# A perceiver block on one core: the mixer's inputs prepared in the attention's last step, its norms on ScalarE, its scan in three units

## The chip, the cores and the metric

The kernel runs on one core of a Trainium2 chip. The metric is device time in microseconds (us); runs of one kernel are compared by their median. The engines are TensorE (PE in the profile, its weight loads PEld), VectorE (DVE), ScalarE (ACT), GpSimd (POOL) and SyncE (SP, which here only starts DMAs). Each engine has its own in-order queue of instructions; between engines the order is kept by semaphores, written by hand.

## The reference, cut to what matters

```python
def _layernorm(x, eps=1e-05): return (x - mean(x)) / sqrt(var(x) + eps)

def xattn(xq, xkv):                      # xq (16, 64, 512), xkv (16, 1601, 512), 16 heads of 32
    q = (xq @ Wq.T).reshape(B, SQ, 16, 32)
    kv = (xkv @ Wkv.T).reshape(B, SKV, 2, 16, 32)
    att = softmax(einsum('bxhd,byhd->bhxy', q, k) * 32 ** -0.5)
    return einsum('bhxy,byhd->bxhd', att, v).reshape(B, SQ, 512) @ Wout.T + bout

def mixer(x):                            # x: the layer norm of the residual stream
    xn = x * rsqrt(mean(square(x)) + 1.19e-07)
    M = (xn @ W_m.T).reshape(B, T, 128, 2, 2)
    M = M / maximum(sqrt(sum(square(M))), 1e-6)
    S = prefix product of M over T (64 tokens)
    h = (S @ v_vec).reshape(B, T, 256)
    return x + out_scale * (h @ W_proj.T)

x = x + xattn(_layernorm(x), context)
x = x + mixer(_layernorm(x))
x = x + experts(_layernorm(x))           # top-1 routing to 8 experts with a capacity
```

There are 16 x 64 = 1024 query tokens (`NT`), that is 8 tiles of 128 (`TT`).

## The kernel before, in words

The program is four blocks one after the other: `setup`, `attention`, `mixer` and `experts`. A block begins when all engines have ended the one before.

**Attention.** It goes through 33 steps of four periods. In a period PE projects keys and values of one chunk of the context for half of the heads of a batch, and does one pair of heads of the half-batch before (`gp`, 0 to 127): scores, turning the probabilities, and the mixture `av_ps`. The order inside a period is written out by hand in `PE_STEPS`, `ACT_STEPS` and `DVE_STEPS`. A context tile is turned by PE ("turn"), keys and values are projected, and each of these fills one of three banks `proj` (`BANKS = 3`); ACT copies the high half out (L580, L585, L591), DVE subtracts and writes the low half (L653, L658, L664). The fill number n waits for the low half of fill n - 3:

```python
            def bank_of(n):
                if n >= BANKS:
                    pe.wait_ge(low_done, n - BANKS + 1)
```

How many turns fall into a period is in `TURNS`: in two steps (eight periods) 0, 2, 2, 2 and 3, 2, 2, 0. Every batch (eight pairs) therefore repeats the same eight periods; the steps 1 to 30 have them, 15 times over. `products` (L609) copies the mixture of a pair out of PSUM to `av` on ACT, between `exp` 0 and `exp` 1 of the next pair; POOL adds its two halves into `o` (L406); SP stores `o` and the inverse denominators of each batch (L339, L343). The last four pairs (`LATE`) have no projections left, and ACT and DVE set their pace.

**Mixer.** SP loads W_out, o and the inverse denominators, the bias, x, W_m and more (L844 to L866). PE turns W_out and W_m. Then a loop over the tiles: POOL adds the two parts of `ob` (`osum`, L880) and the bias to `x2` (L884); DVE multiplies by the inverse denominators (`on`, L1086); PE projects (L949); DVE adds to `x2` (L1141), takes the statistics, and, when POOL has the power -1/2 (L900), normalises to `lnw` (L1153); ACT squares (L1041) and scales to `xnb` (L1059); POOL adds the residual (L906); PE turns `xnb` and multiplies by W_m (L959) two and three steps behind; ACT squares the matrices and DVE sums and, for every two tiles, takes the inverse norms and writes `mats` (L1104 to L1119). The scan of the 2x2 matrices (L822 to L837: `step`, `mats`, `turn`, `start`, `far`, `hs`) is done in two halves of eight batches, the first on POOL, the second on DVE. Then PE projects the states (L968), DVE adds them to `x2` (L1125), normalises (L1131), and PE turns the tokens and makes the router's logits (L977).

## Time and profile before

| | us |
|---|---|
| median of 3 runs | 2391.29 (2388.94 to 2392.73) |
| the profiled execution, its own time | 2389.42 |
| its span in the profile | 2387.7 |

| engine | busy us | share of the span | instructions |
|---|---|---|---|
| PE | 2249.3 | 94% | 16124 |
| PEld | 2177.3 | 91% | 16124 |
| DVE | 1303.1 | 55% | 2655 |
| ACT | 1179.5 | 49% | 3158 |
| POOL | 545.1 | 23% | 1417 |

Busy time is an average over the four blocks, which have different limits. In the rows further down, `x512` is a count, `<-` in brackets names what ended the idle time in front of an instruction, and PEclk is the granted clock of TensorE as a share of full speed (1.00 is 2.4 GHz, 0.50 is 1.2 GHz).

### The profile page before, as it was taken

The page shows a single profiled execution, that of the slowest core. Times are in us where ns is not written, and L with a number is a line of the kernel's source. Part 1 is how long each engine was busy: PE and PEld are TensorE (multiplying, and loading weights), DVE is VectorE, ACT ScalarE, POOL GpSimd, SP SyncE. Part 2 cuts the span into 40 slices and gives each one's busy share as a digit, 9 for nine tenths or more (in the row PEclk, how much of TensorE's full clock was granted, in tenths as well). Part 3 has the DMA queues.
Part 4 walks back from the last instruction along what each step waited for, and adds up shares of the span by engine and source line. Part 5 has one row for each costly group of instructions (what it writes and reads, how often), then busy time and mean ns, then how long its engine had stood idle before and what let it go on. Part 6 is the DMA issues. An engine that isn't in the chain of part 4 may idle for free. (4 is left out here: it accounts for less than half of the span.)

```text
span 2387.7 us, 41352 instructions
## 1 busy us (share of the span) xinstructions
PE 2249.3 (94%) x16124; PEld 2177.3 (91%) x16124; DVE 1303.1 (55%) x2655; ACT 1179.5 (49%) x3158; POOL 545.1 (23%) x1417
## 2 busy tenths in 40 slices
PE   7999999999999999999999999999999584599995
PEld 6999999999999999999999999999999353599995
DVE  5566666666666666665666566656665378200002
ACT  2465666566555666566655665556555330111110
POOL 2122222222222222222222222222222156100001
PEclk9999999999999999999999999999999896799998
DMA  5111111111011102011111111111100430477673
GB/s 212 43 41 25 45 30 37 30 36 39 28 39 28 43 27 48 25 41 34 41 26 41 31 40 30 36 34 32 39 14 8 141 124 0 144 248 258 240 261 101
DMA packets 96913, 163.49 MB, mean 68 GB/s; under 512 B 14912, under 2 KB 25664, under 8 KB 96592
## 3 DMA queue, kind: packets, MB, share of 16 engines
q1 hardware_dynamic: 90576, 149.83, 20.0%
q0 software_dynamic: 6144, 11.02, 2.1%
q8 instruction: 129, 2.11, 0.4%
q14 instruction: 64, 0.52, 0.1%
HBM read 145.02 MB, written 15.79 MB: 67 GB/s over the span
## 5 line engine op out<-in xcount | busy, mean ns | idle before, releaser
L658 DVE TENSOR_TENSOR k<-proj,k 64x384 fp32r<-64x384 f32 (+1 forms) x512 | 293.2, 573 | 394.2 <-ACT k L585 390.7
L430 PE MATMUL proj<-wkv_hi,cT_hi 128*128 128x256 f32 (+1 forms) x1664 | 490.4, 295 | 0.0
L431 PE MATMUL proj<-wkv_lo,cT_hi 128*128 128x256 f32 (+1 forms) x1664 | 469.6, 282 | 0.0
L432 PE MATMUL proj<-wkv_hi,cT_lo 128*128 128x256 f32 (+1 forms) x1664 | 469.5, 282 | 0.0
L430 PE MATMUL proj<-cT_hi,wkv_hi 128*128 128x384 f32 (+1 forms) x1024 | 369.8, 361 | 0.6 <-DVE cT_lo L653 0.5
L598 ACT ACTIVATE e<-s_ps,neg_max 128x384 f32<-128x384 f32 (+1 forms) x512 | 301.2, 591 | 109.7 <-DVE neg_max L672 105.8
L432 PE MATMUL proj<-cT_hi,wkv_lo 128*128 128x384 f32 (+1 forms) x1024 | 353.1, 345 | 0.0
L431 PE MATMUL proj<-cT_lo,wkv_hi 128*128 128x384 f32 (+1 forms) x1024 | 351.6, 343 | 0.0
L406 POOL TENSOR_TENSOR o<-av 128x64 f32<-128x64 f32 x128 | 40.9, 320 | 1309.2 <-ACT av L609 1280.4
L430 PEld LDWEIGHTS proj<-wkv_hi,cT_hi 128*128 128x128 f32 (+1 forms) x1664 | 311.2, 187 | 0.6 <-DVE cT_lo L653 0.6
L431 PEld LDWEIGHTS proj<-wkv_lo,cT_hi 128*128 128x128 f32 (+1 forms) x1664 | 311.5, 187 | 0.0
L432 PEld LDWEIGHTS proj<-wkv_hi,cT_lo 128*128 128x128 f32 (+1 forms) x1664 | 310.6, 187 | 0.0
L591 ACT ACTIVATE v<-proj 128x512 fp32r<-128x512 f32 (+2 forms) x288 | 134.0, 477 | 320.3 <-PE proj L432 320.3
L677 DVE TENSOR_TENSOR e<-s_ps,e 128x384 fp32r<-128x384 f32 x620 | 286.9, 496 | 5.0
L585 ACT ACTIVATE k<-proj 64x384 fp32r<-64x384 f32 (+1 forms) x512 | 254.1, 496 | 29.2 <-PE proj L432 24.3
L580 ACT ACTIVATE cT_hi<-proj 128x512 fp32r<-128x512 f32 (+1 forms) x208 | 121.4, 584 | 276.7 <-PE proj L425 274.3
L669 DVE TENSOR_REDUCE mx<-s_ps 128x1 f32<-128x384 f32 (+1 forms) x512 | 256.9, 562 | 0.0
L664 DVE TENSOR_TENSOR v<-proj,v 128x512 fp32r<-128x512 f32 (+2 forms) x288 | 153.2, 541 | 181.0 <-ACT v L591 181.0
L615 ACT ACTIVATE e<-s_ps 128x384 fp32r<-128x384 f32 x620 | 248.1, 445 | 3.0
L483 PE MATMUL s_ps<-ident,e 128*128 128x128 f32 x1612 | 236.3, 272 | 0.8 <-ACT e L598 0.8
L497 PEld LDWEIGHTS av_ps<-e,v 128*128 128x128 f32 (+1 forms) x1664 | 213.1, 188 | 5.5 <-DVE e L677 1.5
L497 PE MATMUL av_ps<-e,v 128*128 128x256 f32 (+1 forms) x1664 | 217.1, 280 | 0.7 <-DVE e L677 0.5
(180 smaller groups left out, 3550.7 us busy)
## 6 DMA issues: line engine op xcount, KB each, us to landing
w<-in_L_ffn_W_dram SPq DMA_DIRECT2D x64, 1024.0 KB, 7.8
ring<-in_ctx_dram SPq DMA_DIRECT2D x192, 256.0 KB
q<-q_dram POOLq DMA_DIRECT2D x128, 32.0 KB, 3.0
o_dram<-o SPq DMA_DIRECT2D x64, 64.0 KB, 1.7
ob<-o_dram SPq DMA_DIRECT2D x16, 256.0 KB, 4.0
disp<-zeros SPq DMA_DIRECT2D x1, 2560.0 KB, 16.3
xin<-disp SPq DMA_DIRECT2D x8, 320.0 KB, 7.1
eout<-y POOLq DMA_DIRECT2D x8, 320.0 KB, 3.1
```

What stands on the lines that cost most here:

```text
L430: pe.matmul(out, w_hi, m_hi, start=first, stop=False)
L431: pe.matmul(out, w_hi, m_lo, start=False, stop=False)
L432: return pe.matmul(out, w_lo, m_hi, start=False, stop=last)
L483: mm = pe.transpose(probs_bank(gp, u)[0:n, k * P:(k + 1) * P], e[:, i * P:i * P + n], ident[:, :])
L497: mm = pe.matmul(av_ps[:, 0:256], v2[0:n, i, 2 * p:2 * p + 2, :, :].rearrange("t h s d -> t (h s d)"), e2[0:n, i, :, :, :].rearrange("t h ...
L585: ins = act.activation(keys_to(s, i, k, sub, 0), keys_out(s, i, k, sub), ACT.Copy)
L598: act.activation(e[:, S_AT[j]:S_AT[j] + SBN[j]], s_ps[:, j, 0:SBN[j]], ACT.Exp, bias=neg_max[:, gp % 2:gp % 2 + 1], accum_out=den4[:, b % ...
L615: ins = act.activation(probs_to(u, k, n, 0), probs_out(gp, u, k, n), ACT.Copy)
L658: ins = dve.tensor_tensor(keys_to(s, i, k, sub, 1), keys_out(s, i, k, sub), keys_to(s, i, k, sub, 0).bitcast(F32), ALU.subtract)
L664: ins = dve.tensor_tensor(values_to(s, i, k, t, 1), values_out(s, i, k, x, t), values_to(s, i, k, t, 0).bitcast(F32), ALU.subtract)
L669: dve.tensor_reduce(mx[:, gp % 2, j:j + 1], s_ps[:, j, 0:SBN[j]], AX.X, ALU.max).then_inc(mx_done, 1)
L677: ins = dve.tensor_tensor(probs_to(u, k, n, 1), probs_out(gp, u, k, n), probs_to(u, k, n, 0).bitcast(F32), ALU.subtract)
```

## The change

- A new class `Early` holds `x2`, `t_all`, `ob`, `db` and both turned weights in memory that the attention has done with. When all projections are filled, SP loads x, W_out, W_m and the first two tiles' o and inverse denominators; the bias comes just ahead. In the last pairs POOL adds the bias to `x2`; after the last mixture PE turns W_out and W_m, ACT and DVE copy them out in turn. The mixer begins with `on`.
- The two parts of a pair's mixture are added in the attention. For that ACT copies them in four instructions of 32 rows instead of two of 64, and POOL adds twice. `o` is kept for a whole batch and stored with one DMA instead of four; `osum` and its loads go.
- In the mixer the normalisation `lnw` goes: ACT squares, scales and adds the residual straight from `x2`, with scale and bias per token (`move`, `more`, `move_n`) that DVE and POOL compute. `xnb` is turned one step behind its tile instead of two.
- The scan has three units: POOL does tiles 0 and 1 (a part of it inside the loop), then tiles 2 and 3; DVE does 4 to 7. The states' tokens are turned three tiles behind the projection instead of two, their normalisation is ACT's, and W_proj is turned after the loop.

```diff
+BIASED = {LATE: range(0, 2), LATE + 1: range(2, 5), LATE + 2: range(5, 8)}
+class Early:
+    def load_o(self, sp, g):
+        sp.dma_start(self.ob[:, g % 2, :, :], self.o_dram[2 * g:2 * g + 2, :, :].rearrange("b r f -> r b f")).then_inc(self.o_in[g % 2], 16)
+        for u in range(2):
+            for h in range(2):
+                r = (2 * u + h) * HD
+                src = self.inv_dram[2 * g:2 * g + 2, h, u, :, :].rearrange("b x k -> b (x k)").partition_broadcast(HD)
+                sp.dma_start(self.db[r:r + HD, g % 2, :, :], src).then_inc(self.o_in[g % 2], 16)
...
# attention, SP
-                for s in range(2):
-                    for h in range(2):
-                        r = (2 * h + s) * HD
-                        sp.dma_start(o_dram[b:b + 1, s, :, h, :, :].rearrange("a u d f -> d (a u) f"),
-                                     o[r:r + HD, :, :, :].rearrange("d u k x -> d u (k x)")).then_inc(o_out, 16)
+                sp.dma_start(o_dram[b, :, :], o[:, b % 2, :]).then_inc(o_out[b % 2], 16)
...
+            sp.dma_start(bias[:, :], early.bout.partition_broadcast(P)).then_inc(early.bias_in, 16)
+            sp.wait_ge(filled, len(USES))
+            early.load_x(sp, 0)
+            early.load_x(sp, 1)
+            early.load_wout(sp)
+            early.load_o(sp, 0)
+            early.load_wm(sp)
+            early.load_o(sp, 1)
             store(B - 1)
# attention, POOL
+                for g in BIASED.get(gp, ()):
+                    pool.wait_ge(early.bias_in, 16)
+                    pool.wait_ge(early.x_in[g // (TT // 2)], 16)
+                    pool.tensor_tensor(early.x2[:, g, :], early.x2[:, g, :], bias[:, :], ALU.add).then_inc(xb_done, 1)
+                    pool.wait_ge(xb_done, g + 1)
                 pool.wait_ge(av_read, gp + 1)
-                pool.tensor_tensor(o[:, p % 2, p // 2, :], av[:, gp % 2, 0, :], av[:, gp % 2, 1, :], ALU.add).then_inc(o_done, 1)
+                rows = slice(64 * (p % 2), 64 * (p % 2) + 64)
+                pool.tensor_tensor(av[rows, 0, :, :], av[rows, 0, :, :], av[rows, 1, :, :], ALU.add).then_inc(s_added, 1)
+                pool.wait_ge(s_added, gp + 1)
+                pool.tensor_tensor(o[rows, b % 2, p // 2 * SQ:p // 2 * SQ + SQ], av[rows, 0, 0, :], av[rows, 0, 1, :], ALU.add).then_inc(o_done, 1)
# attention, PE, behind the last mixture
+            for n in range(2 * DC):
+                if n >= SBANKS:
+                    pe.wait_ge(pre_dve if n % 2 else pre_act, (n - SBANKS) // 2 + 1)
+                for c, piece in enumerate(early.pieces(n)):
+                    mm = pe.transpose(s_ps[:, n % SBANKS, c * P:(c + 1) * P], piece, ident[:, :])
+                mm.then_inc(pre_turned, 1)
# attention, ACT
-                for ab in range(2):
-                    rows = slice(64 * ab, 64 * ab + 64)
-                    src = av_ps[rows, P * ab:P * ab + P].rearrange("r (s x) -> r s x", s=2)
-                    ins = act.activation(av[rows, gp % 2, :, :], src, ACT.Copy)
+                for h in range(2):
+                    for part in range(2):
+                        rows = slice(64 * h + 32 * part, 64 * h + 32 * part + 32)
+                        to = slice(64 * (gp % 2) + 32 * h, 64 * (gp % 2) + 32 * h + 32)
+                        ins = act.activation(av[to, part, :, :], av_ps[rows, P * h:P * h + P].rearrange("r (s x) -> r s x", s=2), ACT.Copy)
                 ins.then_inc(av_read, 1)
# mixer, the scan's two new functions (before: one, scan, with n a half)
+        def runs(engine, link, way, n, units, steps):
+            for t in steps:
+                for j in range(2):
+                    ins = engine.tensor_tensor(step[:, way, j, :, :, 0:units * UR], left, right, ALU.mult)
+                link(ins)
+                link(engine.tensor_tensor(m[:, :, :, :, t], step[:, way, 0, ...], step[:, way, 1, ...], ALU.add))
+        def states(engine, link, way, n, units):
+            for r in range(1, RUNS):
+                for j in range(2):
+                    ins = engine.tensor_tensor(turn2[:, way, j, :, 0:units * UB], last[:, :, j, :, r - 1, RUN - 1], before, ALU.mult)
+                link(ins)
+                link(engine.tensor_tensor(start[:, :, batches, r], turn2[:, way, 0, ...], turn2[:, way, 1, ...], ALU.add))
+            # far (two products) and hs (their sum, then_inc h_done[n])
# mixer, POOL
+            for g in range(TT):
+                first(g)
+                second(g)
+                if g == 5:
+                    pool.wait_ge(mats_done, NORM_T)
+                    runs(pool, link, 0, 0, 1, [1, 2])
+                if g == 6:
+                    runs(pool, link, 0, 0, 1, [3, 4])
+            runs(pool, link, 0, 0, 1, [5, 6, 7])
+            states(pool, link, 0, 0, 1)
+            pool.wait_ge(mats_done, 2 * NORM_T)
+            runs(pool, link, 0, 1, 1, range(1, RUN))
+            states(pool, link, 0, 1, 1)
# mixer, ACT, per tile g
+                    act.activation(sq[:, :], x2[:, g, :], ACT.Square, bias=move[:, g, 1:2], scale=move[:, g, 0:1], accum_out=ss[:, g:g + 1]).then_inc(ss_done, 1)
+                    act.activation(xnb[:, g % 2, :], x2[:, g, :], ACT.Identity, bias=move_n[:, g, 1:2], scale=move_n[:, g, 0:1]).then_inc(xn_done, 1)
+                    act.activation(x2[:, g, :], x2[:, g, :], ACT.Identity, bias=move[:, g, 1:2], scale=more[:, g:g + 1]).then_inc(res_done, 1)
# mixer, DVE, per step g: the new order
+                x2 sum, statistics, square_sums(g - 3), norm_top, move and more, over_sums(g + 1), mean_square(g),
+                norm_inverse, move_n, over_norms
+            runs(dve, link, 1, 2, 2, range(1, RUN))
+            states(dve, link, 1, 2, 2)
```

## Rows read from the trace of the kernel before

**Rows 1.** Windows by stage: length; busy PE, PEld, DVE, ACT, POOL; PEclk; DMA.

```profile
53.70:1844.70 1791.00, 1790.10 (x13084) 1763.16 (x13085) 1112.61 (x2273) 1062.42 (x2861) 429.12 (x1262) 1.00 0.13 34
1882.40:1896.90 14.50, 7.28 (x20) 4.51 (x21) 1.07 (x1) 2.39 (x4) 3.48 (x8) 0.50 0.95 285
1896.90:1964.60 67.70, 53.63 (x269) 35.00 (x267) 47.53 (x75) 20.55 (x40) 32.56 (x33) 0.95 0.54 169
1964.60:1992.70 28.10, 14.07 (x104) 13.69 (x104) 19.36 (x26) 5.65 (x11) 25.32 (x32) 0.75 0.00 1
1992.70:2018.50 25.80, 6.02 (x8) 2.37 (x8) 24.77 (x47) 0.00 (x0) 14.57 (x18) 0.57 0.00 0
2018.50:2044.10 25.60, 23.59 (x120) 15.82 (x120) 17.43 (x42) 6.06 (x9) 6.01 (x8) 0.90 0.00 1
```

**Rows 2.** ACT's groups by shape, 130 to 1840 us: busy us, mean ns, idle before.

```profile
L615 ACT ACTIVATE e<-s_ps 128x384 fp32r<-128x384 f32 x486 | 224.6, 488 | 3.0
L609 ACT ACTIVATE av<-av_ps 64x128 f32<-64x128 f32 x242 | 64.4, 266 | 1.4
```

**Rows 3.** Timeline of ACT in one period with three turns: start, us, instruction.

```profile
494.60 0.55 ACT L609 ACTIVATE av<-av_ps 64x128 f32<-64x128 f32 x2
495.17 0.58 ACT L598 ACTIVATE e<-s_ps,neg_max 128x384 f32<-128x384 f32 x1
496.30 0.97 ACT L585 ACTIVATE k<-proj 64x384 fp32r<-64x384 f32 x2
```

**Rows 4.** Timeline of DVE and PEld, three periods: low half, then the waiting load.

```profile
498.46 0.69 DVE L653 TENSOR_TENSOR cT_lo<-proj,cT_hi 128x512 fp32r<-128x512 f32 x1
499.29 0.19 PEld L430 LDWEIGHTS proj<-wkv_hi,cT_hi 128*128 128x128 f32 x1
...
511.53 1.12 DVE L658 TENSOR_TENSOR k<-proj,k 64x384 fp32r<-64x384 f32 x2 [2.43 <-ACT k L585]
513.09 0.19 PEld L430 LDWEIGHTS proj<-wkv_hi,cT_hi 128*128 128x128 f32 x1
...
525.32 1.12 DVE L658 TENSOR_TENSOR k<-proj,k 64x384 fp32r<-64x384 f32 x2 [2.43 <-ACT k L585]
526.75 0.19 PEld L430 LDWEIGHTS proj<-wkv_hi,cT_hi 128*128 128x128 f32 x1
```

**Rows 5.** Timeline, the last mixture: a weight load that waited for DVE.

```profile
1873.66 0.75 DVE L677 TENSOR_TENSOR e<-proj,e 128x384 fp32r<-128x384 f32 x2 [0.46 <-ACT e L615]
...
1874.47 0.53 PEld L497 LDWEIGHTS av_ps<-e,v 128*128 128x128 f32 x4 [0.67 <-DVE e L677]
```

**Rows 6.** Timeline, the attention's end and the mixer's first instruction.

```profile
1875.97 0.32 POOL L406 TENSOR_TENSOR o<-av 128x64 f32<-128x64 f32 x1 [5.32 <-ACT av L609]
1876.31 1.73 SPq L339 DMA_DIRECT2D o_dram<-o  x4
1878.09 1.23 SPq L343 DMA_DIRECT2D inv_dram<-inv_den  x2
1882.44 0.40 SPq L856 DMA_DIRECT2D wout<-in_L_xattn_Wout_dram  x1
```

**Rows 7.** Timeline, the mixer's first tile: DVE, PE, DVE.

```profile
1892.17 1.07 DVE L1086 TENSOR_TENSOR on<-osum,db 128x512 f32<-128x512 f32 x1 [17.42 <-POOL osum L880]
...
1893.39 5.39 PE L949 MATMUL op<-woutT,on 128*128 128x512 f32 x8 [1.37 <-DVE on L1086]
...
1901.81 0.68 DVE L1141 TENSOR_TENSOR x<-op,x 128x512 f32<-128x512 f32 x1
```

**Rows 8.** Timeline of PE: the matrices of tiles 6 and 7.

```profile
1975.72 7.31 PE L959 MATMUL mp<-mxnT,wmT 128*128 128x128 f32 x64
```

**Rows 9.** Timeline of DVE in its half of the scan.

```profile
2000.29 1.18 DVE L822 TENSOR_TENSOR step<-mats 128x256 f32<-128x256 f32 x2
2001.50 2.27 DVE L824 TENSOR_TENSOR mats<-step 128x256 f32<-128x256 f32 x1
2003.81 4.83 DVE L822 TENSOR_TENSOR step<-mats 128x256 f32<-128x256 f32 x2
```

More of the change, by code:

```diff
@@ L647, in _ @@
             products(ALL_PAIRS - 1)
+            for n in range(0, 2 * DC, 2):
+                act.wait_ge(pre_turned, n + 1)
+                act.activation(early.turned_to(n), s_ps[:, n % SBANKS, :], ACT.Copy).then_inc(pre_act, 1)
         @block.vector
@@ L714, in _ @@
             denominators(B - 1)
+            for n in range(1, 2 * DC, 2):
+                dve.wait_ge(pre_turned, n + 1)
+                dve.tensor_copy(early.turned_to(n), s_ps[:, n % SBANKS, :]).then_inc(pre_dve, 1)
 KJ = 4
@@ L728, with mixer @@
 RUNS = SQ // RUN
-HB = B // 2
-HR = HB * RUNS
 NORM_T = 2
-def mixer(nc, ident, x2, t_all, back, pmax, kept, x, Wout, bout, W_m, v_vec, W_proj, out_scale, Wr, o_dram, inv_dram, disp, weights):
+UNIT = NORM_T * P
+UNITS = NT // UNIT
+UB = B // UNITS
+UR = UB * RUNS
+def mixer(nc, ident, early, x2, t_all, back, pmax, kept, v_vec, W_proj, out_scale, Wr, disp, weights):
     with ExitStack() as ctx:
@@ L765, in mixer @@
         inv = sb("inv", [P, HALF])
-        step = sb("step", [P, 2, 2, 2, 2, HR])
-        start = sb("start", [P, 2, 2, HB, RUNS])
-        turn2 = sb("turn2", [P, 2, 2, 2, HB])
-        far = sb("far", [P, 2, 2, 2, HALF])
+        step = sb("step", [P, 2, 2, 2, 2, 2 * UR])
+        start = sb("start", [P, 2, B, RUNS])
+        turn2 = sb("turn2", [P, 2, 2, 2, 2 * UB])
+        far = sb("far", [P, 2, 2, 2, 2 * UNIT])
         hs = sb("hs", [P, 2, NT])
@@ L812, in norm_at @@
             return slice(at, at + NORM_T * P)
-        def scan(engine, link, n):
-            m = mats[:, :, n * HALF:(n + 1) * HALF].rearrange("p (i j) (r t) -> p i j r t", i=2, t=RUN)
-            engine.wait_ge(mats_done, HT * (n + 1))
-            for t in range(1, RUN):
+        def runs(engine, link, way, n, units, steps):
+            at = slice(n * UNIT, (n + units) * UNIT)
+            m = mats[:, :, at].rearrange("p (i j) (r t) -> p i j r t", i=2, t=RUN)
+            for t in steps:
@@ L819, in scan @@
                 for j in range(2):
-                    left = m[:, :, j, :, t].unsqueeze(2).to_broadcast([P, 2, 2, HR])
-                    right = m[:, j, :, :, t - 1].unsqueeze(1).to_broadcast([P, 2, 2, HR])
-                    ins = engine.tensor_tensor(step[:, n, j, :, :, :], left, right, ALU.mult)
+                    left = m[:, :, j, :, t].unsqueeze(2).to_broadcast([P, 2, 2, units * UR])
+                    right = m[:, j, :, :, t - 1].unsqueeze(1).to_broadcast([P, 2, 2, units * UR])
@@ L831, in scan @@
                 link(ins)
[L832 removed]
+                link(engine.tensor_tensor(start[:, :, batches, r], turn2[:, way, 0, :, 0:units * UB], turn2[:, way, 1, :, 0:units * UB], ALU.add))
             for j in range(2):
[L834 to L835 removed]
+                first = start[:, j, batches, :].rearrange("p b r -> p (b r)").unsqueeze(1).unsqueeze(3).to_broadcast([P, 2, units * UR, RUN])
@@ L971, in logits @@
             def logits(k):
-                pe.wait_ge(emptied, NPREP + TT + k + 1)
+                pe.wait_ge(emptied, T0 + k + 1)
                 if k == 0:
@@ L1159, in _ @@
                     dve.wait_ge(small_in, 32)
-                    for n in range(2):
-                        dve.tensor_copy(start[:, n, :, :, 0], vv[:, :].unsqueeze(2).to_broadcast([P, 2, HB])).then_inc(started, 1)
-                if g >= NORM_T + 2 and g % NORM_T == 0 and g < TT + 2:
-                    over_norms(g // NORM_T - 2)
-            over_norms(TT // NORM_T - 1)
-            scan(dve, link, 1)
+                    dve.tensor_copy(start[:, :, :, 0], vv[:, :].unsqueeze(2).to_broadcast([P, 2, B])).then_inc(started, 1)
+            dve.wait_ge(mats_done, 4 * NORM_T)
+            dve.wait_ge(started, 1)
+            runs(dve, link, 1, 2, 2, range(1, RUN))
+            states(dve, link, 1, 2, 2)
             for g in range(TT + 1):
```

323 lines of the change are left out of this document (157 added, 166 removed).

## The prediction

> **What bounds the kernel now.** I read the busy time by stage first [rows 1]. In the long attention stage, 53.7 to 1844.7 us, TensorE (PE) is busy 1790.1 of 1791.0 us: it has no waits there, so nothing that other engines save in that stage counts, and any wait that is added to PE counts in full. ACT is busy 1062 of the 1791 us and DVE 1113, so both have room on average, but an average says nothing of when their work is due. The mixer is the other kind of stage: from the first block instruction at 1882.4 us [rows 6] to 2044.1 us it lasts 161.7 us, of which PE is busy 104.6 (sum of the five stage rows of it), and in its four parts the limit changes: inputs (to 1896.9), the loop over eight token tiles (to 1964.6, where the last tile's `x2` sum ends), the norms of the last matrices (to 1992.7), the scan on DVE (to 2018.5), the states' projection (to 2044.1). What follows, routing and the experts, isn't changed; I take it as it is. The chain of waits starts only at 2064.7, so it doesn't show this; the timeline of each engine does.
>
> The change therefore has two sides: it takes work out of the mixer's 161.7 us, and it puts instructions into the attention, where PE has no slack of its own. I price both.
>
> **Attention: the products' copies.** `products` copied `av_ps` with two instructions of 64 rows; it now needs four of 32 rows. One of 64x128 takes 266 ns [rows 2]. How long one of 32 rows takes, the trace doesn't show. An instruction's length here goes by its columns: 128x384 takes 488 ns [rows 2], and 64x384 takes 0.97 us for two [rows 3], 485 ns each. So I price a 32-row copy at 266 ns; the lower bound is half of that, 133 ns, if rows did count. The two copies fill the slot from 494.60 to 495.17 us between `exp` 0 and `exp` 1 [rows 3]; four are 0.54 us longer. Queued behind them on ACT without a gap are `exp` 1, `exp` 2, the high half of the keys (starting 496.30), and the next turn; DVE subtracts the low halves right behind that. Who waits for those: PE fills three `proj` banks in turn, and each fill waits until DVE has emptied the bank three fills earlier.
>
> The Trainium skill, VectorE: DVE Perf Modes (the section on the TRN2 errata), gives a ScalarE copy out of PSUM as 172 cycles plus its columns at 1.2 GHz whatever its rows, 250 ns here, an estimate 16 ns under the 266 of the row. By it the added time is 0.50 us and the stall below 15.5 instead of 18.5 us; I go by the row.
>
> So the question is how late DVE may be. In the period with three turns DVE ends the turn's low half at 499.15 (498.46 + 0.69) and PE loads the weights that need the bank at 499.29: slack 0.14 [rows 4]. In a period with two turns the keys' low half ends at 512.65 and PE loads at 513.09: 0.44. In another it is 526.44 to 526.75: 0.31. From DVE's end to a load that waited for it takes 0.06 us (1874.41 to 1874.47) [rows 5]. The stall is 0.54 + 0.06 less the slack: 0.46, 0.16, 0.29. Eight periods make two steps, and they repeat: one of the three-turn kind, three at 0.44 (one shown, I take the two of the other step as the same), one at 0.31, one two-turn period whose chunk is the long one (its 450 columns give PE more to do first, counted as nothing), and two without turns (their fills come much later). That is 0.46 + 3 x 0.16 + 0.29 = 1.23 us in each two steps, 15 times over: **+18.5 us**. PE's delay doesn't repair itself, since ACT and DVE wait for PE at the start of the next period and the slack is then the same again. Bounds: with 133 ns a copy nothing is added, 0; with the same slack in the long-chunk period and 0.1 us more for refilling PE's pipe after each of 75 to 90 stalls, 28.
>
> **Attention's last four pairs.** There the chain is neg_max, `exp`, `products`, `high`, back to neg_max, and ACT runs from `exp` 0 to the last `high` without a pause, so everything behind the copies is on it. Four steps and the last `products` give 5 x 0.54 = **+2.7 us**. The eight bias additions on POOL (128x512) run while POOL only waits for `av`, and the loads were issued once the last bank was filled; I cost them at nothing. If a load is later than the pair that waits behind it, the adds are 1.3 us each at the end, 10 at most.
>
> **The end of the block.** POOL's one addition of 0.32 us at 1875.97 [rows 6] becomes two, of 64x128 and 64x64, with a wait between: **+0.5** (0 to 0.8). The store is one DMA instead of four, so SP's issues go from 1.73 + 1.23 us to about 0.43 + 1.23: **-1.3**. PE's eight turns of weights and their eight copies start when the last product is done and end within some 3 us, less than the 6.15 us between the last addition's end and the mixer's first instruction; hidden by the stores' landing.
>
> **Mixer, inputs.** Now the first `on` runs at 1892.17 after 17.42 us idle, and the first `x2` sum ends at 1902.49 [rows 7], 20.05 us after the block starts. With the inputs there, `on` (1.07) can run at once, then the eight matmuls, 5.39 us as now [rows 7], at the granted 0.50 of that stretch [rows 1] (that is 1.2 GHz), then the sum, 0.68, and some 0.3 of semaphores: 7.4. **-12.6** (-14 to -10).
>
> **Mixer, loop.** From the first sum's end to the last's it takes 62.1 us, seven steps of 8.9. PE's matmuls stay; it is busy 53.6 us of this stage [rows 1], so at PE's pace alone a step would take under 7.7. POOL loses `osum`, the bias and the residual; DVE loses a 128x512 normalisation and gains three small ones; ACT gains a residual. But `on` moves behind the statistics of the tile ahead, and on every second tile DVE's reciprocal and two products now stand ahead of the scale that `xnb` waits for, with the other norms behind it as before. I take the two as equal: **0** (-8, PE's pace, to +4).
>
> **Mixer, last norms.** 28.1 us now [rows 1]: the matrices of tiles 6 and 7 start at 1975.72 [rows 8], 11.1 us after the last sum, since a tile's turn came two steps behind its sum. Now it is one step: they start when tile 7 has gone through statistics, two powers, square, `xnb` and its turn. I estimate 5.5 us for that chain (4 to 8): **-5.6** (-7 to -3).
>
> **Scan.** DVE's share is as large as before (two units, four tiles). It took 25.8 us, of which about 5.3 was waiting: while POOL ran `far` and `hs`, a pair of DVE's products took 4.83 us instead of 1.18, and a single sum 2.27, some 1.7 more than half such a pair [rows 9]. POOL now has two units one after the other, and they run beside the whole of DVE's scan; the losses stay about the same, a little more: **+0.7** (-4 to +10).
>
> The Trainium skill, SBUF — State Buffer, section SBUF: two separate sides, says that a GpSimd instruction and a DVE one with two SBUF inputs exclude each other for the whole instruction. The pair of 4.83 us agrees with that. By it DVE's scan would lose all of POOL's second unit, some 8 us more, an estimate: 2401 us.
>
> **States.** Still three small groups of PE work a tile, 25.6 us of which PE is busy 23.6 [rows 1]; a longer lag can't shorten it: **+0.4** (-3 to +3).
>
> **Sum**, from the profiled execution's own 2389.4 us (span 2387.7; the median of the runs is 2391.3, 0.1% higher): attention +18.5 + 2.7 + 0.5 - 1.3 = +20.4; mixer -12.6 - 5.6 + 0.7 + 0.4 = -17.1; 2389.4 + 3.3 = **2392.7 us**, 0.14% above. A change of under 0.2% (4.8 us) can't be told from none.
>
> **The rivals.**
> A, the attention hides the copies. If a copy of 32 rows is half as long, or the bank waits are reached with more room than the loads show, the 18.5 go: 2374. For it: ACT is idle 40% of the stage. Against: no row shows an instruction that is shorter for fewer rows. It decides once the added time is under 0.2 us a pair. Chance 0.22.
> B, stalls as forecast, but the mixer gives some 25 us, because the loop, freed of POOL, runs at PE's pace, the -8 above: 2385. Against: the norms' chain on DVE stays. Chance 0.13.
> C, slower: POOL becomes the bound of the scan. `project_states` 2 waits for POOL's second unit. Two half-wide units pay every instruction's fixed part twice, and the second runs beside DVE's scan; with the loss that DVE had beside `far` and `hs`, 5.3 us, once more, and some 3 us of POOL's own behind it, 8 us: 2401. Against: most of POOL's first unit is done before DVE's scan starts. It decides when POOL's second unit ends after DVE's `hs`. Chance 0.20.
> The forecast has 0.45, with a range of its own of 2385 to 2402.
>
> **The numbers.** Faster by over 0.2%: A's 0.22, half of B, 0.02 of the forecast: 0.30. Within: 0.26 of the forecast, half of B: 0.33. Slower: C and 0.17 of the forecast: 0.37. The range leaves out half of A and the upper end of C: 2376 to 2405.
>
> **What would show it.** Right: in the attention stage PE idle before the values' first load, released by DVE's `k` or `cT_lo`, near 1.2 us in eight pairs, and the mixer starting some 20 us later; first `x2` sum 7 us after the block starts. Wrong in the first step: that stage still 1791 us long. C: PE's `op<-wpT,hs` released by POOL's `hs`. What makes the whole wrong most easily is the size of the slack: 0.1 us in it is 7 us in the sum.

## The result, and the profile after

The changed kernel takes **2410.64 us** (median of 4 runs, 2407.32 to 2410.99), the kernel before 2392.01 in the runs beside it: a ratio of 1.0077 (95% interval 1.0060 to 1.0095), 0.77% slower, and above the forecast's range of 2376 to 2405. The profiled execution is 2410.53 us (span 2408.8), against 2389.42 (2387.7).

The same stages as in [rows 1], cut at the same landmarks:

```profile
55.80:1872.80 1817.00, 1810.52 (x13085) 1765.58 (x13086) 1110.89 (x2273) 1130.31 (x3107) 484.08 (x1384) 1.00 0.12 33
1913.60:1920.90 7.30, 5.39 (x8) 2.09 (x8) 1.76 (x2) 0.00 (x0) 1.19 (x6) 0.77 0.56 148
1920.90:1981.90 61.00, 49.96 (x256) 33.47 (x257) 38.69 (x88) 26.12 (x43) 14.39 (x26) 0.97 0.34 113
1981.90:2006.90 25.00, 18.79 (x106) 15.58 (x105) 17.44 (x28) 6.54 (x12) 19.92 (x46) 0.80 0.00 1
2006.90:2032.40 25.50, 0.61 (x2) 0.00 (x0) 24.47 (x47) 0.00 (x0) 18.93 (x35) 0.57 0.00 0
2032.40:2063.40 31.00, 27.84 (x120) 19.82 (x120) 14.67 (x41) 11.77 (x17) 4.38 (x8) 0.78 0.00 1
```

The attention stage was 1791.0 us with PE busy in 1790.1 of it; now it is 1817.0 with 1810.5. The mixer's first sum ends 7.3 us after the block starts, not 20; the last stage is 31.0 us long, not 25.6. By terms, each from a landmark of the two traces to the next (TensorE's first keys fill and last fill, its last product of `av`, DVE's first and eighth `x2` sum, its first `step`, its `hs`, the copied logits):

| term | forecast | measured, us |
|---|---|---|
| start, up to the first keys fill | 0 | 53.6 to 55.8: +2.2 |
| attention's copies | +18.5 | 1790.95 to 1816.70: +25.8 |
| last four pairs | +2.7 | 30.4 to 33.7: +3.3 |
| block end and mixer's inputs | -0.8 - 12.6 | 27.6 to 14.7: -12.9 |
| mixer's loop | 0 | 62.1 to 61.0: -1.1 |
| last norms | -5.6 | 28.2 to 25.0: -3.2 |
| scan | +0.7 | 25.8 to 25.5: -0.3 |
| states | +0.4 | 25.5 to 31.0: +5.5 |
| routing and experts | 0 | 343.6 to 345.3: +1.7 |
| sum | +3.3 | +21.1 |

**The attention.** Where DVE's low half ended ahead of the waiting load [rows 4], the load now waits for it, here 0.05 and 0.06 us behind the end (507.64 to 507.69, 535.71 to 535.77); before, the same group of loads had 0.6 us of idle time in the span, and now has 19.0. Most of the added 26 us stands in the weight loads: PEld was not busy for 27.8 us of the stage and now is for 51.4, while PE's own busy time grew by 20.4 us with the same products.

```profile
506.95 0.69 DVE L733 TENSOR_TENSOR cT_lo<-proj,cT_hi 128x512 fp32r<-128x512 f32 x1
507.69 0.19 PEld L497 LDWEIGHTS proj<-wkv_hi,cT_hi 128*128 128x128 f32 x1 [0.24 <-DVE cT_lo L733]
...
534.59 1.12 DVE L738 TENSOR_TENSOR k<-proj,k 64x384 fp32r<-64x384 f32 x2 [3.13 <-ACT k L661]
535.77 0.19 PEld L497 LDWEIGHTS proj<-wkv_hi,cT_hi 128*128 128x128 f32 x1 [0.42 <-DVE k L738]
```

```profile
L497 PEld LDWEIGHTS proj<-wkv_hi,cT_hi 128*128 128x128 f32 (+1 forms) x1664 | 311.2, 187 | 19.0 <-DVE k L738 12.7
```

ACT's timeline around the copies ([rows 3] before), first a period whose copies are those of an odd pair, then an even one:

```profile
701.94 0.20 ACT L674 ACTIVATION_READ_ACCUMULATOR e<-s_ps,neg_max 128x1 f32 x1
702.17 1.10 ACT L686 ACTIVATE av<-av_ps 32x128 f32<-32x128 f32 x4
703.29 0.58 ACT L674 ACTIVATE e<-s_ps,neg_max 128x384 f32<-128x384 f32 x1
...
716.03 0.20 ACT L674 ACTIVATION_READ_ACCUMULATOR e<-s_ps,neg_max 128x1 f32 x1
716.12 1.10 ACT L686 ACTIVATE av<-av_ps 32x128 f32<-32x128 f32 x4
717.25 0.58 ACT L674 ACTIVATE e<-s_ps,neg_max 128x384 f32<-128x384 f32 x1
```

From the accumulator's end to the next `exp` it is 1.15 us (702.14 to 703.29) for the odd pair and 1.02 for the even one (716.23 to 717.25); it was 0.46 before for both. The copies themselves are equally long, 1.10 us. But in even pairs the first one starts 0.11 us before the accumulator's read ends, in odd pairs 0.02 to 0.03 us behind it. So the slot between the accumulator's end and the next `exp` grew by 0.55 us in half of the periods, as forecast, and by 0.69 in the other half.

**The mixer's start** ([rows 6, 7] before): two additions, one store and two, and then `on` at once.

```profile
1907.90 0.46 POOL L469 TENSOR_TENSOR av<-av 64x128 f32<-64x128 f32 x1 [6.34 <-ACT av L686]
1908.44 0.32 POOL L471 TENSOR_TENSOR o<-av 64x64 f32<-64x64 f32 x1
1908.78 0.34 SPq L384 DMA_DIRECT2D o_dram<-o  x1
1909.17 1.24 SPq L387 DMA_DIRECT2D inv_dram<-inv_den  x2
1913.61 0.40 SPq L924 DMA_DIRECT2D wp<-in_L_attn_W_proj_dram  x1
...
1913.65 1.07 DVE L1131 TENSOR_TENSOR on<-ob,db 128x512 f32<-128x512 f32 x1 [2.10 <-PEq L323]
```

**The last norms.** PE's timeline ([rows 8] before). The 64 products start 6.4 us behind the last sum instead of 11.1, but take 9.68 us, not 7.31: PE had waited 3.09 us and its turns behind the wait take 1.11 us for four, not 0.6 to 0.65 as where the granted clock is 1.00.

```profile
1987.43 1.11 PE L998 MATMUL tp<-ident,xnb 128*128 128x128 f32 x4 [3.09 <-ACT xnb L1094]
1988.34 9.68 PE L1016 MATMUL mp<-mxnT,wmT 128*128 128x128 f32 x64
```

**The states' tail.** ACT now normalises the tokens (L1113, 0.81 us), and the copy that the logits need (L1074) is queued behind it; PE waits 1.64 us, and then its granted clock falls:

```profile
2053.57 0.81 ACT L1113 ACTIVATE t_all<-x,move 128x512 f32<-128x512 f32 x1 [1.90 <-DVE move L1227]
2054.29 0.57 ACT L1074 ACTIVATE mxnT<-tp 128x512 f32<-128x512 f32 x1
2054.92 1.88 PE L1034 MATMUL mp<-wr,mxnT 128*128 128x8 f32 x8 [1.64 <-ACT mxnT L1074]
...
2059.99 3.42 PE L1034 MATMUL mp<-wr,mxnT 128*128 128x8 f32 x16
```

### The profile page after: what moved, and what is told of

The parts are those of the page before. It is cut to its first block and busy times, and to the rows that moved or that the text cites. A ratio compares the mean times of both kernels' runs of the same rounds, so it can differ in the third digit from the quotient of the medians.

```text
span 2408.8 us, 41736 instructions
## 1 busy us (share of the span) xinstructions
PE 2276.7 (95%) x16124; PEld 2189.1 (91%) x16124; DVE 1291.8 (54%) x2674; ACT 1262.8 (52%) x3426; POOL 589.8 (24%) x1574
## 3 DMA queue, kind: packets, MB, share of 16 engines
q1 hardware_dynamic: 85584, 145.63, 19.1%
## 5 line engine op out<-in xcount | busy, mean ns | idle before, releaser
L469 POOL TENSOR_TENSOR av<-av 64x128 f32<-64x128 f32 x128 | 57.9, 452 | 1261.5 <-ACT av L686 1171.2
```

## The experiments

Times are medians; ratios are to the kernel before, on the same chip, with 95% intervals. A stage is measured between the landmarks of the table above.

### The copies in the attention

**e1_moved**, the changed kernel with the copies at another place of ACT's order:

```
-ACT_STEPS = [("turn", 0), ("exp", 0), ("products", 0), ("exp", 1), ...
-             ... ("turn", 2), ("values", 0), ...
+ACT_STEPS = [("turn", 0), ("exp", 0), ("exp", 1), ...
+             ... ("turn", 2), ("products", 0), ("values", 0), ...
```

> The changed kernel with one edit: the step that copies the products stands behind the third turn instead of behind the first exponential, where ACT of the kernel before waits 1.0 to 1.5 us for the values' bank in each period. Theory (four copies delay the emptying of the keys' and the turn's banks, and PE waits for it): the 25.8 us of PE waits of the changed kernel go, 2410.6 - 25.8 = about 2385, 0.3% below the kernel before; PE idle ahead of the first values load, released by DVE, near 0 again. Rival (the four copies cost by their own time, or POOL's additional sum and wait do, wherever they stand): about 2410.

Measured: 2384.14 us, 0.9965 (0.9951 to 0.9979); 26.5 us less for a line of order, and faster than the kernel before. The attention stage by windows:

```profile
55.90:1846.70 1790.80, 1789.89 (x13082) 1762.90 (x13083) 1113.27 (x2273) 1133.20 (x3106) 484.40 (x1383) 1.00 0.12 33
```

ACT and POOL are as busy as in the changed kernel (1133 and 484 us), and PE waits no more. It was where the copies stood, not what they or POOL's second sum cost.

**e7_before_moved**, the same edit in the kernel before:

> The kernel before with its two copies moved behind the third turn, nothing else: a control. Theory (the kernel before has no stall of PE in the attention, so there is nothing for the move to win): 2392, within 0.2%, and the stage from the first keys' fill to the last fill 1791 us as before. Rival (the place is better in itself and part of the gain of the moved copies had nothing to do with the four): 2385 or less.

Measured: 2393.85 us, 1.0005 (0.9995 to 1.0015); stage 1790.9. The place is worth nothing where there is no stall.

**e2_four_copies**, four copies in the kernel before, to the same rows:

```
-                    rows = slice(64 * ab, 64 * ab + 64)
+                    for part in range(2):
+                        rows = slice(64 * ab + 32 * part, 64 * ab + 32 * part + 32)
```

> The kernel before with one edit: the two copies of 64 rows become four of 32 rows, to the same rows, nothing else. Theory (a copy's length goes by its columns and each pair's slot grows by 0.55 us): 1.23 us in each 8 periods, 15 times, and 2.7 in the last pairs: about 2392 + 21 = 2413; the 0.15 us more that odd pairs cost in the changed kernel is not seen, since no row is shifted. Rival A of the prediction (32 rows take half as long): 2392. Rival (the whole of 25.8 is due to the number of copies alone): 2392 + 25.8 + 2.7 = 2420.

Measured: 2415.51 us, 1.0092 (1.0075 to 1.0108). The stage:

```profile
55.80:1865.80 1810.00, 1808.62 (x13083) 1765.29 (x13084) 1111.88 (x2273) 1122.92 (x3106) 428.42 (x1261) 1.00 0.13 34
```

1810.0 us, **+19.1** where the forecast's slacks gave 18.5; its slots are 1.01 us in every period. Rival A falls, and so does the rival of 25.8. The forecast's slacks were right for the slot that it assumed, and one by one: from PE's first scores of a pair to those of the next (mean of 14 batches), five of the eight periods are longer than before by 0.46, 0.17, 0.29, 0.18 and 0.17 us, where the forecast had 0.46, 0.16, 0.29, 0.16 and 0.16. In the changed kernel the same five are longer by 0.61, 0.17, 0.45, 0.19 and 0.31: the first, third and fifth, whose copies are those of odd pairs, have some 0.15 us more.

**e3_odd_order**, odd pairs' copies in the opposite order:

```
-                for h in range(2):
-                    for part in range(2):
+                for h in ((1, 0) if gp % 2 else (0, 1)):
+                    for part in ((1, 0) if gp % 2 else (0, 1)):
```

> The changed kernel with one edit: in odd pairs the four copies run in the opposite order, so that the first one goes from rows 96 to 127 to the same rows, instead of from rows 0 to 31 to rows 64 to 95. Theory (a copy to other rows than it comes from does not overlap the read of the accumulator ahead of it, 0.024 us behind it instead of 0.11 us ahead of its end): the 0.14 us more in the slot of odd pairs goes, three periods in eight are 0.15 us shorter, 15 times: 2410.6 - 6.8 = about 2404. Rival (what counts is that the rows written don't begin at 0) and rival (the 0.15 us comes from elsewhere): about 2410.6, with the slot of odd pairs at 1.155 us as before.

Measured: 2409.59 us, 1.0069 (1.0052 to 1.0085), and odd slots still of 1.15 us. A first copy from rows 96 to 127 to the same rows doesn't overlap either, so a shift of rows is not the cause; this run leaves both rivals standing.

**e5_rows_0**, odd pairs to rows 0 to 63 as well:

```
...
-                        to = slice(64 * (gp % 2) + 32 * h, 64 * (gp % 2) + 32 * h + 32)
-                        ins = act.activation(av[to, part, :, :], ...
+                        to = slice(32 * h, 32 * h + 32)
+                        ins = act.activation(av[to, gp % 2, part, :, :], ...
```

> The changed kernel with one edit: the four copies of every pair, odd ones too, go to rows 0 to 63 of a buffer that has two places side by side, and POOL's second sum moves the odd pairs' result to rows 64 to 127. Theory (an instruction of ACT starts 0.11 us before the end of the one ahead of it only where the rows that it reads and writes begin where those of that one begin; the order of the copies could not show it, since rows 96 to 127 begin elsewhere too): the slot of odd pairs falls from 1.155 to 1.01 us, the attention stage from 1816.7 to 1849 wouldn't do: it falls by 3 x 0.15 x 15 = 6.8 to about 1810, which the four copies to unshifted rows gave, and the time to about 2404. Rival (the 0.15 us of odd pairs comes from POOL's second sum or from a semaphore): slot and time as in the changed kernel, 2410.

Measured: 2400.51 us, 1.0035 (1.0021 to 1.0050). An odd pair's slot in ACT's timeline:

```profile
699.08 0.20 ACT L674 ACTIVATION_READ_ACCUMULATOR e<-s_ps,neg_max 128x1 f32 x1
699.17 1.10 ACT L686 ACTIVATE av<-av_ps 32x128 f32<-32x128 f32 x4
700.29 0.58 ACT L674 ACTIVATE e<-s_ps,neg_max 128x384 f32<-128x384 f32 x1
```

1.01 us (699.28 to 700.29), though POOL still does its second sum: the 0.14 us come from where the odd pairs' copies go. The last instruction of the last fill starts at 1865.64 us, in the changed kernel at 1872.48, 6.8 us earlier; 0.85 of this lies ahead of PE's first scores (96.02 against 96.87), so the edit gave back 6.0 of the 6.8 that were worked out. The span fell by 10.0, of which 0.9 lie in the mixer and 2.0 in routing and the experts (343.3 us, close to the kernel before).

The **start** (+2.2) is no work of the change: the first keys fill comes at 53.1 (e5_rows_0) to 55.9 us (e1_moved) in kernels of either kind, and at 55.8 in e2_four_copies, whose start is that of the kernel before.

### The mixer

**e13_after_on_ahead**, the changed kernel with the product for the next tile ahead of this tile's sum again:

```
             for g in range(TT + 3):
+                if g + 1 < TT:
+                    over_sums(g + 1)
                 if g < TT:
                     dve.wait_ge(proj_done, g + 1)
...
-                if g + 1 < TT:
-                    over_sums(g + 1)
                 if g < TT:
                     mean_square(g)
```

> The changed kernel with one edit: in the mixer's loop the product with the denominators for the next tile stands ahead of this tile's sum on DVE, as in the kernel before; everything else as in the changed kernel. Theory (its place behind the statistics makes PE wait, and the price of 0 for the loop held only because this loss and PE's own gain cancel): the loop from the first to the last sum falls from 61.0 to about 55, and the time to 2402 to 2405. Rival (the 8.5 us that this edit won beside the moved copies came with a low granted clock in that kernel's first two tiles): a loop of 59 to 61 us, 2408 to 2411.

Measured: 2400.75 us, 1.0037 (1.0024 to 1.0050). Its loop:

```profile
1920.60:1977.10 56.50, 46.78 (x250) 31.79 (x249) 37.71 (x88) 25.82 (x43) 15.34 (x26) 0.99 0.34 115
```

56.5 us instead of 61.0. In the changed kernel `on` followed the sum and its statistics, and PE waited 3.40 us for it:

```profile
1929.48 0.69 DVE L1186 TENSOR_TENSOR x<-op,x 128x512 f32<-128x512 f32 x1 [3.40 <-PE op L1007]
...
1932.15 1.07 DVE L1131 TENSOR_TENSOR on<-ob,db 128x512 f32<-128x512 f32 x1
1933.27 3.70 PE L1007 MATMUL op<-woutT,on 128*128 128x512 f32 x8 [3.40 <-DVE on L1131]
```

So the forecast's 0 was two terms that nearly cancel: -5.6 for the work that left the loop, and +4.5 for the new place of `on`. The time fell by 9.9 us, more than the loop: the last norms took 22.8 us instead of 25.0 (the 64 products 7.31) and the states 28.3 instead of 31.0, though neither's code changed, and that is not shown to be this edit's doing.

**e4_lag_2**, the changed kernel with the shorter lag alone, ACT still normalising:

```
-            for g in range(TT + 4):
+            for g in range(TT + 3):
...
-                if 3 <= g < TT + 3:
-                    k = g - 3
+                if 2 <= g < TT + 2:
+                    k = g - 2
...
-                    logits(g - 4)
+                    logits(g - 3)
```

> The changed kernel with one edit: in the states' projection the turn of a tile's tokens stands two tiles behind its projection instead of three, the logits three instead of four, ACT's copies in step; the normalisation stays on ACT. Theory (the longer lag leaves four turns and sixteen products behind the last projection, and PE runs them at a granted 0.50): the stretch from DVE's states to the copied logits falls from 31.0 us by 2.5 for the lag, and by some 2 more if the granted clock stays at 1.0 to the end: 2406 to 2408. Rival (the normalisation on ACT with its three small steps on DVE and POOL sets the pace): 31 us, 2410.6.

**e15_lag_3_dve**, the normalisation on DVE alone, with the long lag:

```
-                    act.activation(t_all[:, g, :], x2[:, g, :], ACT.Identity, bias=move[:, g, 1:2], scale=move[:, g, 0:1])...
...
-                    dve.tensor_scalar(move[:, k, 1:2], mv[:, k, 0:1], move[:, k, 0:1], -1.0, ALU.mult, ALU.mult)...
+                    dve.tensor_scalar(t_all[:, k, :], x2[:, k, :], mv[:, k, 0:1], move[:, k, 0:1], ALU.subtract, ALU.mult)...
```

> The changed kernel with one edit: the last normalisation by one DVE instruction as in the kernel before, with the long lags of three and four tiles kept. With the kernels that had the lag of two alone and both edits this parts the two. Theory (either costs alone: 1.5 us for the lag, some 2 for ACT's normalisation): from DVE's states to the copied logits about 29 us instead of 31, and about 2408. Rival (the lag alone is the cause, and ACT's normalisation is hidden under it): 31 us, 2410.6. Rival (ACT's normalisation alone): 28 us, 2407.5.

**e6_dve_normalise**, both edits:

> The changed kernel with the whole states' projection as before: lags of two and three tiles and the last normalisation by one DVE instruction instead of one of ACT with a small one of DVE. Theory (lag, and ACT's 0.8 us instruction with the copies queued behind it, lengthen the tail): from DVE's states to the copied logits 25.5 to 27 us instead of 31.0, and 2410.6 - 4 to 5 = about 2406. Rival (the stretch is longer for PE's granted 0.50 alone, which depends on where PE waits, and the lag of two has given all there is to gain): 29.7 us, 2408, as with the lag alone.

Measured: 2407.92 us, 1.0062 (1.0045 to 1.0079); 2405.57, 1.0047 (1.0032 to 1.0063); 2406.64, 1.0059 (1.0042 to 1.0076). The states by windows, up to the last sum and behind it; the changed kernel first (19.9 and 11.1), then the three in this order:

```profile
2032.40:2052.30 19.90, 18.38 (x73) 10.68 (x74) 13.31 (x36) 6.81 (x10) 3.83 (x7) 0.87 0.00 0
2052.30:2063.40 11.10, 9.46 (x49) 9.14 (x48) 1.36 (x5) 4.96 (x7) 0.55 (x1) 0.61 0.01 1
```

```profile
2032.20:2053.10 20.90, 20.15 (x85) 11.89 (x85) 13.29 (x35) 7.30 (x11) 3.83 (x7) 0.85 0.00 0
2053.10:2061.90 8.80, 7.15 (x37) 6.97 (x36) 1.38 (x6) 4.41 (x6) 0.55 (x1) 0.63 0.01 2
```

```profile
2035.20:2053.10 17.90, 17.19 (x74) 10.40 (x74) 15.08 (x35) 2.62 (x5) 5.23 (x7) 0.90 0.00 0
2053.10:2060.50 7.40, 7.32 (x49) 7.23 (x48) 2.07 (x6) 3.44 (x5) 0.78 (x1) 0.69 0.01 2
```

```profile
2031.50:2051.50 20.00, 19.27 (x85) 12.00 (x85) 15.27 (x35) 3.17 (x6) 5.22 (x7) 0.87 0.00 1
2051.50:2059.40 7.90, 6.69 (x37) 6.51 (x36) 2.07 (x7) 2.89 (x4) 0.78 (x1) 0.65 0.00 0
```

31.0 us fall to 29.7 with the lag, to 25.3 with DVE's normalisation, to 27.9 with both. These stretches scatter: with the changed states' code six kernels (the changed one, e1_moved, e3_odd_order, e5_rows_0, e13_after_on_ahead, e8_scan_two) took 28.3 to 31.3 us, with the former code six (the kernel before, e2_four_copies, e7_before_moved, e6_dve_normalise, e9_moved_states, e10_on_ahead) 25.4 to 27.9. The 29.7 of e4_lag_2 lies in the first range, the 25.3 of e15_lag_3_dve below the second. So it is ACT's normalisation that lengthens the states, by 3 to 6 us against e15_lag_3_dve, which has the same lag; what the longer lag does beside it, these runs do not part from the scatter. It moves work behind the last sum (49 products there instead of 37). All four have a granted clock of 0.61 to 0.69 in the tail; in the trace of the kernel before it was 0.96 and the tail 5.6 us, but in e2_four_copies, with the same code there, 7.2.

**e8_scan_two**, POOL's share of the scan as one unit behind the loop:

```
...
-            runs(pool, link, 0, 0, 1, [5, 6, 7])
+            pool.wait_ge(mats_done, 2 * NORM_T)
+            runs(pool, link, 0, 0, 2, range(1, RUN))
             pool.wait_ge(started, 1)
-            states(pool, link, 0, 0, 1)
-            pool.wait_ge(mats_done, 2 * NORM_T)
-            runs(pool, link, 0, 1, 1, range(1, RUN))
-            states(pool, link, 0, 1, 1)
+            states(pool, link, 0, 0, 2)
...
```

> The changed kernel with the scan in two halves again: POOL scans the first four tiles as one unit after the loop, DVE the last four. Theory (DVE's half sets the end in both, POOL ends earlier either way, so three units are worth nothing that PE waits for): 2410, within 0.2%, POOL's states ending 10 us or more before DVE's. Rival (POOL's two narrow units shorten what runs beside DVE's scan, or lengthen it): more than 5 us off, up or down, with DVE's scan changed from its 25.5 us by as much.

Measured: 2410.68 us, 1.0079 (1.0063 to 1.0096), DVE's scan 25.8 us, POOL's states 9.1 us ahead of DVE's. Three units are worth nothing that shows in the time; rival C falls.

### PE's waits and its granted clock

**e9_moved_states**, the edits of e1_moved and e6_dve_normalise together:

> The changed kernel with two edits that were run alone: the products' copies behind the third turn, and the whole states' projection as before (lags of two and three tiles, normalisation by DVE). Theory (the two act in different stages, so their gains add): 2384.1 - 3 to 4 = 2380 to 2381. Rival (the shorter states' projection only shifts when PE waits and its granted clock falls): 2384, as with the moved copies alone.

Measured: 2382.22 us, 0.9952 (0.9936 to 0.9969): 1.9 us below e1_moved, within what the runs scatter (2378.4 to 2383.7), so the time does not decide between the two. The states took 25.8 us, against 28.3 in e1_moved.

**e11_pe_filled**, that kernel with PE's two waits filled by added work; `idle(n, to)` issues n turns of the identity:

```
+                if g == TT:
+                    pe.wait_ge(proj_read, TT - 1)
+                    idle(18, op[0][:, 0:P])
...
+                if g == TT:
+                    idle(8, mp[:, 1, 0:P])
```

> The kernel with moved copies and the former states' projection, in which PE fills two waits with turns of the identity into a free bank that nobody reads: 18 ahead of the last tile's turn in the mixer's loop (a wait of some 3 us) and 8 ahead of the turn of the second-last tile's tokens (some 1.5 us). Added work only. Theory (the granted clock falls to 0.50 after such waits, and the 64 products and the tail behind them then take up to twice as long): granted 1.0 in both stretches, the last 64 products 7.0 us as in the kernel before instead of 8 to 9.4, the tail behind the last sum 6 to 7 us, the time 1 to 4 us below the kernel without the turns. Rival (the clock falls for another reason, or the turns are only in the way): the same time or up to 2 us more, with 0.50 in the tail.

Measured: 2379.70 us, 0.9949 (0.9932 to 0.9965), not told apart from e9_moved_states by its time. PE's timeline, each time the added turns (L1039) and what came behind:

```profile
1959.19 2.13 PE L1039 MATMUL op<-ident 128*128 128x128 f32 x18
...
1962.95 7.31 PE L1016 MATMUL mp<-mxnT,wmT 128*128 128x128 f32 x64
...
2027.19 1.07 PE L1039 MATMUL mp<-ident 128*128 128x128 f32 x8
...
2030.25 1.97 PE L1034 MATMUL mp<-wr,mxnT 128*128 128x8 f32 x16
```

7.31 us for the 64 products and 1.97 for the last logits, against 9.68 and 3.42 in the changed kernel. With the wait filled the clock didn't fall, as expected, and in the three kernels below that fill both waits the 64 products took 7.31 us as well. But e4_lag_2 and e5_rows_0 had the 7.31 behind an unfilled wait of 3.10 us, where the changed kernel had 9.68 behind 3.09, so the wait alone doesn't settle it.

**e12_scan_filled**, 140 more turns during the scan:

> As the kernel with the two waits filled, with 140 more turns of the identity ahead of the third tile's states, while PE waits some 25 us for the scan. Theory (after that wait the granted clock is 0.50 for about 6 us, in which two to three tiles' products take 3.7 us a tile instead of 1.9): granted 1.0 from the scan's end on, DVE's states to the last sum 3 to 4 us shorter than 20.0, the time 3 us below the kernel with two waits filled. Rival (in this stretch DVE's sums and the chain behind them set the pace, not PE; or the turns end after the scan): no gain, or a loss by what the turns are late.

Measured: 2378.92 us, 0.9939 (0.9923 to 0.9956). Inconclusive: the turns took 15.4 us and ended 11 us before the scan did, where the granted clock was 0.50 again. e16_scan_filled_230, below, has turns almost to the scan's end.

### The best version

**e10_on_ahead**, e9_moved_states with the edit of e13_after_on_ahead:

> The kernel with moved copies and the former states' projection, and one more edit: in the mixer's loop the product with the denominators for the next tile stands again ahead of this tile's sum on DVE, as in the kernel before, instead of behind the tile's statistics. Theory (PE waits for it at the start of tiles 1 to 3, about 2 us each, and later PE's own work or the norms set the pace): the loop from the first to the last sum falls from 61 us by 3 to 6, and the time by as much, 2375 to 2378. Rival (the predicted cost of 0 for this move holds: the other work of DVE and PE sets the pace): 61 us, 2380 to 2381.

Measured: 2373.38 us, 0.9922 (0.9905 to 0.9938), loop 56.4 us. That is 8.8 us less than e9_moved_states, more than expected, because the loop there was not 61 us but 64.9: in e9_moved_states, e1_moved and e15_lag_3_dve the first two tiles behind the first sum ran at a granted clock of 0.67, against 0.90 in the changed kernel, and took 20.5 to 20.7 us instead of 16.8.

**e14_all_edits**, the same with the two waits filled:

> The kernel with all edits that won something: moved copies, former states' projection, the denominators' product ahead of the sum, and PE's two waits filled. Theory (the gains add): 2373.4 - 1 to 2.5 = 2371 to 2372.5. Rival (with the shorter loop PE waits elsewhere, and the turns win nothing): 2373.4.

Measured: 2374.22 us, 0.9914 (0.9900 to 0.9927): the turns win nothing that shows in the time.

**e16_scan_filled_230**, 230 turns during the scan:

> The kernel with all edits, and 230 turns of the identity on PE during the scan, since the 140 of the earlier kernel took 0.11 us each and ended 11 us ahead of the scan's end, with the granted clock back at 0.50 by then. Theory (the two tiles behind the scan are slowed by the low clock): granted near 1.0 from the scan's end on, the third tile's products 1.9 instead of 3.75 us, DVE's states to the last sum 2 to 3 us shorter than 20.3, and the time as much below that of the kernel with all edits. Rival (the chain of DVE, POOL and turns sets the pace behind the scan): the products 1.9 us, but the stretch 20 us and the time the same.

Measured: 2372.13 us, 0.9907 (0.9891 to 0.9922). The first 4 us behind the scan and the stretch to the last sum, in e14_all_edits and here:

```profile
2002.50:2006.50 4.00, 3.25 (x4) 1.19 (x5) 3.73 (x9) 0.00 (x0) 0.99 (x2) 0.50 0.00 0
2002.50:2022.60 20.10, 19.36 (x86) 12.10 (x86) 15.32 (x36) 3.22 (x6) 5.23 (x7) 0.87 0.00 1
```

```profile
2002.10:2006.10 4.00, 1.96 (x4) 0.68 (x4) 3.79 (x11) 0.00 (x0) 0.96 (x2) 1.00 0.00 0
2002.10:2021.50 19.40, 17.34 (x86) 10.92 (x86) 15.26 (x37) 3.23 (x6) 5.23 (x7) 1.00 0.00 0
```

A granted 1.00 instead of 0.50 halves PE's work there (1.96 us for 3.75) but shortens the stretch by 0.7 us only: PE then waits for DVE's tokens. The rival has most of it, and the two times are not told apart. Without any added work, e10_on_ahead is the version to keep: 0.8% faster than the kernel before, 1.5% faster than the changed one.

## Why the prediction was wrong, step by step

Of the 17.8 us between the forecast's +3.3 and the measured +21.1, 7.3 come from the attention's copies, 5.1 from the states, 2.4 from the last norms and 3.9 from the start and the experts, whose code the change leaves as it was; the other terms give back some 1.0.

- **Attention's copies, +18.5: the mechanism was right, the size not.** It measured +25.8. The step that failed is "four are 0.54 us longer": that holds for even pairs (and for all in e2_four_copies, +19.1), but in odd pairs, which go to rows 64 to 127, the first copy loses its overlap with the instruction ahead of it, 0.14 us more. Those copies stand in four periods of eight, of which three are bounded by DVE: 0.15 + 0.15 + 0.14 us more there, 15 times over, is 6.6 us, the difference between e2_four_copies and the changed kernel (6.7); e5_rows_0 gave back 6.0 of it. The prediction counted the length of the copies alone, and not whether the first of them still overlaps the instruction ahead of it.
- **The price of a copy** held: 264 ns for 32 rows in e2_four_copies, 266 in the changed kernel, 266 of the row. The estimate of 250 ns that the prediction worked out from the Trainium skill, VectorE: DVE Perf Modes (the section on the TRN2 errata), is 14 to 16 ns short of these.
- **States, +0.4: failed.** It measured +5.5, at the upper end of what kernels with this code had (28.3 to 31.3 us for the 25.5 before). The step priced the lag and PE's busy time and gave nothing to the normalisation that moved to ACT. There it takes 0.81 us instead of 0.54, comes behind a small DVE instruction of 0.20 (L1227), and stands ahead of the copy that the logits wait for. e15_lag_3_dve has 25.3 us with that one edit.
- **Last norms, -5.6:** -3.2 here, and -5.4 (28.2 to 22.8) in e5_rows_0, where the 64 products ran in 7.0 us from first to last start instead of 9.4. The chain was 6.4 us for the 5.5 estimated; the products took 2.4 us more than before at PE's lower clock, for which the forecast had no term; and what follows them took 0.8 us less.
- **Loop, 0:** -1.1, but as the sum of -5.6 and +4.5 (e13_after_on_ahead), so that the total came near was luck. A term set to 0 because gains and losses look equal deserved both prices.
- **Inputs and block end, -13.4:** -12.9. **Scan, +0.7:** -0.3. **Last four pairs, +2.7:** +3.3. These three held.
- **Rivals.** A fell with e2_four_copies. B wanted 25 us from the mixer; from the last product of `av` to the logits the change gave 11.8 (169.1 to 157.3 us), and with `on` in its old place 20.2 (148.9, in a trace in which the 64 products also ran in 7.31 us), so B fell too. C fell: POOL's second unit ended 4.8 us ahead of DVE's states, and e8_scan_two cost nothing.

The rule that the prediction cited against the change, the exclusion of DVE and POOL in the Trainium skill, SBUF — State Buffer, section SBUF: two separate sides, shows in the trace, but not with the 8 us that the prediction worked out by it. While POOL's `far` and `hs` run, DVE's three tiny instructions last as long as POOL's:

```profile
2023.81 0.19 DVE L915 TENSOR_TENSOR start<-turn 128x16 f32<-128x16 f32 x1
...
2024.14 2.15 POOL L918 TENSOR_TENSOR far<-mats,start 128x512 f32<-128x512 f32 x2
2024.35 0.95 DVE L915 TENSOR_TENSOR start<-turn 128x16 f32<-128x16 f32 x1
2025.34 1.09 DVE L913 TENSOR_TENSOR turn<-mats,start 128x16 f32<-128x16 f32 x2
2026.37 1.26 POOL L920 TENSOR_TENSOR hs<-far 128x512 f32<-128x512 f32 x1
2026.46 1.21 DVE L915 TENSOR_TENSOR start<-turn 128x16 f32<-128x16 f32 x1
```

0.95, 1.09 and 1.21 us for 0.19, 0.28 and 0.19: 2.6 us. Beside POOL's products four of DVE's pairs take 1.55 us and three of its sums 0.89, not the 1.22 and 0.62 of those behind them: 2.1. That is 4.7 in all, for the 5.3 that the forecast read from the kernel before; the eight more did not come.

What stays open: why the granted clock falls in one kernel's trace and not in another's with the same code at that place and the same wait (the 64 products took 7.0 to 9.4 us from first to last start behind a wait of 3.1 us), and the experts' +1.7, which e1_moved (343.6) doesn't have; over all the kernels this stage took 342.6 us (e7_before_moved) to the changed kernel's 345.3.

## What to carry to other kernels

A stage in which TensorE never waits can be hurt by half a microsecond on an engine that is 40% idle: ask not how busy the engine is but whose deadline is queued behind the added instruction, and put it where that engine waits anyway; here that one line was worth 26 us (e1_moved), and in the kernel before, which had no stall, nothing (e7_before_moved). When work is moved between engines, look for the instruction that it now stands ahead of in the new queue, as with the normalisation ahead of ACT's copy and `on` behind the statistics. A price of zero for a move with gains and losses should be two numbers.

## What the runs showed of the hardware

Consecutive ACT instructions overlap by 0.10 to 0.12 us in these traces where both begin at row 0 in what they read and in what they write (`exp` behind a turn's copy, `k` behind `e`, the first copy of an even pair behind the accumulator's read). Where the rows read or written begin elsewhere than those of the instruction ahead, the next one starts 0.01 to 0.03 us behind its end: the second to fourth of the copies, `exp` behind the copies, a turn's copy behind the keys' second half, the first copy to rows 64 to 127 and, in e3_odd_order, from and to rows 96 to 127. `exp` and the turn's copy begin at row 0 themselves, so it is not enough that the later instruction does. Whether two instructions overlap that both begin at the same row other than 0, no run shows. The Trainium skill, ScalarE: Activation LUTs, section What ACT_TABLE_LOAD costs, gives about 93 ns for the overlap of instructions that follow each other; the traces come near it, with 0.10 to 0.12 us, for the first kind of pair only.
